# Attention and expert stages of one layer in a single program block, with the router's logits in four column tiles

**Trace summary.** The page is one execution under the profiler, slowest core; times in us unless marked ns, Lnnn a source line. Parts: engine busy times, 40 slices in busy tenths (PEclk is TensorE's granted clock), DMA queues, the critical chain, the costliest instruction groups (busy, mean ns, idle before and its releaser), DMA issues.

```text
span 690.9 us, 13079 instructions
## 1 busy us (share of the span) xinstructions
PE 643.7 (93%) x3644; PEld 521.9 (76%) x3644; DVE 573.7 (83%) x933; ACT 395.8 (57%) x568; POOL 346.7 (50%) x434
## 2 busy tenths in 40 slices
PE   3799999999999997999999999999999999999890
PEld 2466656666566624999999999999999999999880
DVE  5378899999999885887889989989899899895773
ACT  4577788878788773112265565565665665654100
POOL 5367878877787640064223534633435424212544
PEclk9999999999999999999999999999999999999995
DMA  6463444343443610302979999999999999963767
GB/s 205 130 199 108 130 129 131 115 141 116 145 129 117 221 64 28 127 1 65 253 226 308 290 305 285 288 305 294 285 298 297 297 294 288 296 207 104 248 210 273
DMA packets 90846, 137.34 MB, mean 199 GB/s; under 512 B 11096, under 2 KB 51032, under 8 KB 90816
## 3 DMA queue, kind: packets, MB, share of 16 engines
q1 hardware_dynamic: 83456, 112.84, 53.1%
q0 software_dynamic: 7360, 24.12, 10.5%
HBM read 99.70 MB, written 20.97 MB: 175 GB/s over the span
## 4 chain that ended last, share of the span: by engine, by line
PE 54%; DVE 4%; DMA 1%; issue 1%; POOL 0%; ACT 0%; POOLq 0%; DVEq 0%; ACTq 0%
PE ps_h L1404 12%; PE ps_h L1405 12%; PE ps_h L1406 12%; PE ps_y L1421 6%; PE ps_y L1422 6%; PE ps_y L1423 6%; DMA xt<-ys 1%; DVE x L1324 1%; PE ps_y L1431 1%; DVE x_lo L1147 1%; DVE g_f L1160 0%; DVE g_hi L1165 0%; DVE top_i L1198 0%; DVE xt L50 0%; DVE g_lo L1167 0%
## 5 line engine op out<-in xcount | busy, mean ns | idle before, releaser
L1404 PE MATMUL ps_h<-x_hi,w_hi 128*128 128x256 f32 x744 | 210.6, 283 | 2.0 <-DVE x_lo L1147 2.0
L1405 PE MATMUL ps_h<-x_lo,w_hi 128*128 128x256 f32 x744 | 210.1, 282 | 0.0
L1406 PE MATMUL ps_h<-x_hi,w_lo 128*128 128x256 f32 x744 | 209.2, 281 | 0.0
L1404 PEld LDWEIGHTS ps_h<-x_hi,w_hi 128*128 128x128 f32 x744 | 134.4, 181 | 3.8 <-DVE x_lo L1147 2.2
L1405 PEld LDWEIGHTS ps_h<-x_lo,w_hi 128*128 128x128 f32 x744 | 134.2, 180 | 1.2
L1406 PEld LDWEIGHTS ps_h<-x_hi,w_lo 128*128 128x128 f32 x744 | 134.9, 181 | 0.0
L683 PE MATMUL ps_o<-probs,v_t 128*128 128x512 f32 x256 | 120.1, 593 | 0.0
L1013 POOL DMA_INDIRECT ys<-y_sb,slots_out x46 | 50.5, 1099 | 88.2 <-ACT y_sb L1089 74.2
L524 DVE TENSOR_REDUCE qmax<-ps_max 128x2 fp32r<-128x1024 f32 x64 | 78.3, 1224 | 17.1 <-PE ps_max L639 14.8
L86 DVE TENSOR_TENSOR w_lo<-w_f,w_hi 128x1408 fp32r<-128x1408 f32 x50 | 79.0, 1617 | 1.1 <-ACT w_hi L75 0.3
L1078 ACT ACTIVATE silu<-ps_h 128x256 f32<-128x256 f32 (+1 forms) x93 | 33.7, 371 | 78.7 <-PE ps_h L1406 77.7
(11 more groups left out here) (148 smaller groups left out, 1182.3 us busy)
## 6 DMA issues: line engine op xcount, KB each, us to landing
w_f<-in_L_ffn_w_dram SPq DMA_DIRECT2D x46, 704.0 KB, 4.3
w_f<-in_L_ffn_w_dram SPq DMA_DIRECT2D x23, 512.0 KB, 4.8
xt<-x_rows SPq DMA_DIRECT2D x184, 64.0 KB
xd<-in_x_dram SPq DMA_DIRECT2D x64, 128.0 KB, 2.6
kd<-in_ctx_dram SPq DMA_DIRECT2D x64, 128.0 KB, 2.6
xt<-ys SPq DMA_DIRECT2D x12, 512.0 KB, 5.7
w_f<-in_L_ffn_w_dram SPq DMA_DIRECT2D x23, 192.0 KB, 5.9
k_rows<-in_ctx_dram SPq DMA_DIRECT2D x64, 64.0 KB, 2.0
```

Source lines behind the costliest of these rows:

```text
L1404: nc.tensor.matmul(acc, hi[:, c, cols], x_hi[b][:, c, :], start=c == 0, stop=False)
L1405: nc.tensor.matmul(acc, hi[:, c, cols], x_lo[b][:, c, :], start=False, stop=False)
L1406: last = nc.tensor.matmul(acc, lo[:, c, cols], x_hi[b][:, c, :], start=False, stop=c == KC - 1)
```

**Timings so far.**

| what | value |
|---|---|
| time, median of 3 runs | 691.85 us (691.64 to 692.53) |
| time of the profiled execution | 692.92 us |
| span of the profiled execution, first to last instruction | 690.9 us |
| TensorE busy, of the span | 643.7 us (93%) |
| VectorE busy | 573.7 us (83%) |
| ScalarE busy | 395.8 us (57%) |
| GpSimd busy | 346.7 us (50%) |
| mean granted clock of TensorE | 0.985 |

**Reference program.**

```python
x = x + _L0_xcond_ref(_layernorm(x, axis=-1), ctx_2048, ctx_2048, itok_B_779_1933)
x = x + _L0_ffn_ref(_layernorm(x, axis=-1), gate_w, w1, w2, w3, sw1, sw2, sw3)
...
scores = jax.nn.sigmoid(xt @ gate_w.T)                       # the logits, [2048, 8]
top_scores, top_idx = jax.lax.top_k(scores, TOP_K)           # two of eight
top_scores = top_scores / (jnp.sum(top_scores, axis=-1, keepdims=True) + 1e-20) * ROUTED_SCALE
combine = jnp.sum(jax.nn.one_hot(top_idx, E) * top_scores[..., None], axis=1)
h, u = einsum('td,edh->eth', xt, w1), einsum('td,edh->eth', xt, w3)
routed = einsum('etd,te->td', einsum('eth,ehd->etd', silu(h) * u, w2), combine)
shared = silu(xt @ sw1) * (xt @ sw3) @ sw2
return routed + shared
```

**Patch.** Both stages are now in one program block, so each engine goes on from its attention work to its expert work behind semaphores alone. The logits no longer accumulate over the four parts of the inner dimension: each part's product goes to 32 partitions of its own, and the turn, now a matmul with a matrix of ones and zeros, sums the four. Logits of 12 tiles come first, those of the last four between the second and third column block of the first shared group; scores are taken of 12 tiles and then of four. The last two tiles of the normalised input are turned by TensorE and no longer by DMA and VectorE. The last residual sum goes from GpSimd to VectorE, the low half of the shared downward weights from VectorE to GpSimd, and the rounding of the hidden values of the five early shared groups from VectorE to ScalarE. The steps that make the table of slots are spread among the products of the first shared groups. The diff, cut to its core:

```diff
-def split_low(nc, weights, part, p, made):
+def split_low(nc, weights, part, p, made, eng):
...
-        nc.vector.tensor_tensor(lo[:, :, :], f[:, :, :], hi[:, :, :].bitcast(F32), ALU.subtract).then_inc(made, 1)
+        eng.tensor_tensor(lo[:, :, :], f[:, :, :], hi[:, :, :].bitcast(F32), ALU.subtract).then_inc(made, 1)
...
-        for t in range(NT - 4, NT):
-            store(t, t % 2, 2 if t == NT - 1 else t % 2)
-        sp.wait_ge(xhat_stored, 16 * NT)
+        for t in range(NT - 4, NT - 2):
+            store(t, t % 2, t % 2)
+        for t, b in ((NT - 2, 2), (NT - 1, 0)):
+            sp.wait_ge(xhat_made, t + 1)
+            sp.dma_start(xn_rows[bass.ts(t, P), :], x_hat[b][:, :]).then_inc(last_stored, 16)
...
-        add_attention(NT - 1)
         tile_sigma(NT - 1, calls + 3)
+        pool.wait_ge(whi_made, 4)
+        split_low(nc, weights, 2, 0, lower_split, nc.gpsimd)
...
+        weights_high(1)
         step(NT - 1, 0, 1)
-        weights_high(1)
-        step(NT - 1, 1, 1)
-        numerators(NT - 1, 1)
-        weights_high(2)
-        tile_norm(NT - 2, 0)
-
-        def logits(q):
-            act.wait_ge(logits_ready, q + 1)
-            nc.scalar.activation(logits_t[:, bass.ts(q, L)], ps_max[0:E, q % 2, :], ACT.Copy).then_inc(logits_made, 1)
-
-        logits(0)
-        tile_copy(NT - 3)
-        tile_norm(NT - 1, 2)
-        tile_copy(NT - 2)
-        for q in range(1, dims["early_logits"]):
-            logits(q)
-        tile_copy(NT - 1)
+        keep["act"] = {"step": step, "numerators": numerators, "tile_norm": tile_norm, "tile_copy": tile_copy,
+                       "weights_high": weights_high}
 
     @block.vector
     def _(dve):
         nc.vector.memset(zeros_f[:, :], 0.0).then_inc(consts_made, 1)
         nc.vector.memset(ones_f[:, :], 1.0)
+        nc.vector.memset(gate_t[:, :, :], 0.0)
         for b in range(2):
...
+        nc.vector.tensor_reduce(gate_sum[:, :], ident[:, :].rearrange("p (c e) -> p e c", c=KC)[:, 0:E, :], AX.X, ALU.add)
...
+        def add_last():
+
+            dve.wait_ge(x1_landed, 32)
+            dve.wait_ge(attn_made, NT)
+            nc.vector.tensor_tensor(x1[:, NT - 1, :], x1[:, NT - 1, :], attn[:, :], ALU.add).then_inc(x1_last, 1)
+            dve.wait_ge(x1_last, 1)
...
-            split_low(nc, weights, part, 0, wlo_made)
+            split_low(nc, weights, part, 0, wlo_made, nc.vector)
...
+        weights_low(0)
         step(NT - 1, 0, 1, NT // 2 - 1)
-        weights_low(0)
-        step(NT - 1, 1, 1, NT // 2 - 1)
-        turn_sums(NT - 1, 1)
-        normalize(NT - 1)
         weights_low(1)
-        tile_turn(NT - 3, 1)
-        tile_stats(NT - 1)
-        tile_turn(NT - 2, 0)
-        dve.wait_ge(whi_made, 4)
-        weights_low(2)
-        tile_turn(NT - 1, 1)
+        keep["dve"] = {"step": step, "turn_sums": turn_sums, "normalize": normalize, "add_last": add_last,
+                       "tile_stats": tile_stats, "tile_turn": tile_turn}
...
-        pe.wait_ge(row_made, NH)
-        for q in range(dims["early_logits"]):
-            pe.wait_ge(xt_made, (q + 1) * (L // P))
-            if q >= 2:
-                pe.wait_ge(logits_made, q - 1)
-            for c in range(KC):
-                last = nc.tensor.matmul(ps_max[0:E, q % 2, :], gate_t[:, c, :], xt[:, c, bass.ts(q, L)], start=c == 0,
-                                        stop=c == KC - 1)
-            last.then_inc(logits_ready, 1)
...
+    keep["heads"] = NH
...
-    block = ctx.enter_context(nc.Block("experts"))
...
+        pool.wait_ge(first["weighed"], NH)
...
+    PART = (slice(0, NT - L // P), slice(NT - L // P, NT))
+
+    def early(G):
+
+        return isinstance(G, int) and G < NA
+
...
+        def round_hidden(G, m):
+
+            r = HR[m]
+            act.wait_ge(S["gf_made"], 3 * G + m + 1)
+            if at_least(G, 1):
+                act.wait_ge(S["y_ready"], 2 * G)
+            nc.scalar.activation(g_hi[0:r, m, :], g_f[0:r, m, :], ACT.Copy).then_inc(S["ghi_made"], 1)
+
+        def logits(q):
+            act.wait_ge(S["logits_ready"], q + 1)
+            nc.scalar.activation(logits_t[:, bass.ts(q, L)], ps_l[:, q % 2, :], ACT.Copy).then_inc(S["logits_made"], 1)
+
+        def exponents(n):
+
+            tiles = PART[n]
+            act.wait_ge(S["logits_turned"], n + 1)
+            nc.scalar.activation(e_neg[:, tiles, :],
+                                 ps_r[:, 0, :].rearrange("p (i e) -> p i e", e=E)[:, tiles, :], ACT.Exp,
+                                 scale=-1.0).then_inc(S["exp_made"], 1)
+
+        def take_tile(n):
+            act.wait_ge(S["tile_turned"], n + 1)
+            nc.scalar.activation(xt[:, :, bass.ts(NT - 2 + n, P)], ps_y[n][:, :].rearrange("p (c t) -> p c t", c=KC),
+                                 ACT.Copy).then_inc(first["xt"], 1)
+
...
-        for s in range(-NA, 2 - NA):
-            split_x(s, s % 2)
-
-        for n, q in enumerate(range(dims["early_logits"], T // L)):
-            act.wait_ge(S["logits_ready"], n + 1)
-            nc.scalar.activation(logits_t[:, bass.ts(q, L)], ps_y[n % 2][0:E, :], ACT.Copy).then_inc(S["logits_made"], 1)
-        act.wait_ge(S["logits_turned"], 1)
-        nc.scalar.activation(e_neg[:, :, :], ps_r[:, 0, :].rearrange("p (i e) -> p i e", e=E), ACT.Exp,
-                             scale=-1.0).then_inc(S["exp_made"], 1)
-        for m in range(MH):
-            gate(0, m)
+        head = keep["act"]
+        act.wait_ge(first["k_low"], NH)
+        act.wait_ge(first["q_low"], NH)
+        split_x(-NA, -NA % 2)
+        head["step"](NT - 1, 1, 1)
+        head["weights_high"](2)
+        head["numerators"](NT - 1, 1)
+        head["tile_norm"](NT - 2, 2)
+        for q in range(3):
+            logits(q)
+        split_x(1 - NA, (1 - NA) % 2)
+        head["tile_norm"](NT - 1, 0)
+        head["tile_copy"](NT - 3)
+        exponents(0)
+        take_tile(0)
+        take_tile(1)
+        gate(0, 0)
+        round_hidden(0, 0)
+        gate(0, 1)
+        logits(3)
+        round_hidden(0, 1)
+        gate(0, 2)
+        round_hidden(0, 2)
+        exponents(1)
...
+            if early(G + 1):
+                round_hidden(G + 1, 0)
...
-            if at_most(G, LAST - 1):
-                gate(G + 1, 1)
-                gate(G + 1, 2)
+            for m in range(1, 3):
+                if at_most(G, LAST - 1):
+                    gate(G + 1, m)
+                if early(G + 1):
+                    round_hidden(G + 1, m)
...
+        def hidden_low(G, m):
+
+            r = HR[m]
+            dve.wait_ge(S["ghi_made"], 3 * G + m + 1)
+            if at_least(G, 1):
+                dve.wait_ge(S["y_ready"], 2 * G)
+            nc.vector.tensor_tensor(g_lo[0:r, m, :], g_f[0:r, m, :], g_hi[0:r, m, :].bitcast(F32),
+                                    ALU.subtract).then_inc(S["glo_made"], 1)
...
-        def scores():
-
-            dve.wait_ge(S["exp_made"], 1)
-            nc.vector.tensor_scalar(e_neg[:, :, :], e_neg[:, :, :], 1.0, None, ALU.add).then_inc(S["score_step"], 1)
-            dve.wait_ge(S["score_step"], 1)
-            nc.vector.reciprocal(score[:, :, :], e_neg[:, :, :]).then_inc(S["score_step"], 1)
-            dve.wait_ge(S["score_step"], 2)
-            for i in range(NT):
+            split_low(nc, weights, 2, p, S["lower_lo_made"], nc.vector)
+
+        def scores(n):
...
+            nc.vector.reciprocal(score[:, tiles, :], e_neg[:, tiles, :]).then_inc(S["score_step"], 1)
+            dve.wait_ge(S["score_step"], 4 * n + 2)
+            for i in range(tiles.start, tiles.stop):
...
-        def places():
-
...
+        def expert_starts():
+
...
+            if n == 0:
+                dve.wait_ge(first["xn"], 16 * (NT - 2))
+                dve.wait_ge(first["xn_last"], 32)
+                dve.wait_ge(first["pad"], 32)
+                dve.wait_ge(first["xt"], NT)
...
+        def early_hidden(s, p, G):
+
+            hidden_product(G + 1, 0)
+            if G == 0:
+                slot_weights()
+            if G == 2:
+                read_table()
+            add_x1(s)
+            hidden_low(G + 1, 0)
+            if routed(s + 2):
+                turn(s + 2, 0, p)
+            split_x(s + 2, p)
+            if G == 0:
+                expert_starts()
+            hidden_product(G + 1, 1)
+            if G == 0:
+                slot_places()
+            if G == 1:
+                place_entries(3)
+                place_entries(4)
+            hidden_low(G + 1, 1)
+            hidden_product(G + 1, 2)
+            if G == 0:
+                place_entries(0)
+            if G == 1:
+                place_entries(5)
+            hidden_low(G + 1, 2)
+            if G == 0:
+                place_entries(1)
+                place_entries(2)
+            if G == 1:
+                place_entries(6)
+                place_entries(7)
+
         def step(s, p, h):
             G = NA + s
             if at_least(s, -2) and at_most(s, NX - 2):
@@ -1335,16 +1431,13 @@
```

(192 more changed lines are left out.)

68 lines of the change are left out of this document (31 added, 37 removed).

**Forecast.** TensorE was taken to set the pace: 691.85 us less 21.6 between attention and first group, plus 7 of needed work, 1.5 of waits and 0.5 for the table, gives 679.3; predicted 679 us, range 675 to 684.

**Effect.** New time over old: 1.0069, so slower.

The changed kernel takes 695.73 us (median of 10 runs, 694.26 to 700.11), the kernel before 691.63 us (median of 10, 690.41 to 693.98). The ratio is 1.0069, with a 95% interval of 1.0047 to 1.0092: slower by 0.7%, where 679 us was forecast. The profiled execution took 695.42 us.

What follows compares the result with a forecast made beforehand.

Steps and rivals of the forecast that it cites:

- the products and the boundary: Between attention and first shared group: 4.44 us boundary and 0.68 us wait go; side-by-side logit products cost about 4 us.
- The eight transposes: Before the first shared group, turning the last two input tiles on TensorE adds about 1.8 us.
- first step: Between attention and second shared group: 7 us of needed TensorE work before the groups, 1.5 us of returning waits.
- I count 1.5 us of waits: TensorE's waits around the first shared group, mostly covered by its first block (2.85 us) and first turns.
- near 267: Start of the second shared group on TensorE, in us of trace, some 13 us earlier than 280.26.
- The turns: The 16 turns of logits on TensorE before the shared groups stay at about 1.2 us.
- second step: In the shared groups, making the table of slots competes for VectorE and costs perhaps 0.5 us.
- the forecast sum: Whole kernel: 691.85 - 21.6 + 7 + 1.5 + 0.5 gives 679.3 us.
- The way to the other side: Column tiles run in series, later table delays first routed groups over 5 us; end 694 us; slower given 0.04.
- The premise that TensorE hardly waits: From the first shared group until the end TensorE hardly waits, so the cut from the 21.6 us before should move the end.

**Why the prediction was wrong.**

**The main cause.** The changed kernel is slower than the one before because groups two to four of the shared expert take 50.67 us in place of 42.08, which is more than the 6.74 us that were won ahead of group two. VectorE's work on the table of slots, which used to be partly done before the second group began, now stands in one queue with the hidden values of these groups, and TensorE waits for both. That this queue costs the time is shown from two sides. With the same work in another order on VectorE, and TensorE's sums of the table's entries behind it, the stretch fell to 46.29 us and the kernel to 692.81. With 0.28 to 1.20 us more on VectorE for each block (the rounding put back from ScalarE) it rose to 53.42 us and the kernel to 701.2. A second loss stands ahead of it: TensorE waited 6.35 us and worked at the lower clock before the first group. With that gap alone taken away the kernel took 690.5 us; with both, 685.87, faster than before.

**Right: the products and the boundary.** The forecast took it that the wait at the boundary of the blocks (4.44 us) goes and that four column tiles run side by side, 4 us for all logits. A set of four took 0.96 us at the full clock against 4 x 0.87 us in series, and the wait at the boundary is gone. The eight transposes were put at 1.8 us and took 1.19. The Trainium skill (TensorE: Matmul & The Clock Gate, Part 3: Packing small matmuls) gives three column tiles a gain of 2.38, or 0.79 for each tile; four gave 3.6 here (3.49 / 0.96), or 0.91 for each. What stood behind the 4.44 us was overlooked: before, TensorE went on at 263.79, and ScalarE's copy of the last input tile had ended only at 263.48.

```profile
262.85 0.63 ACT L422 ACTIVATE xt<-x_turned 128x512 f32<-128x512 f32 x1 [2.88 <-DVE x_turned L50]
```

So all but 0.3 us of this wait passed while ScalarE still had work of the attention stage. That work is still there after the change; what went is that TensorE must stand for it.

**Wrong, first step: "I count 1.5 us of waits", the second group "near 267".** It began at 274.37. The forecast saw that weight splits now share VectorE with the tail of attention, but took the last normalised tile to come about as late as before (257.58), and TensorE's own work to cover it. It came at 262.33, and a nearer wait was overlooked: the third set of logits needs the first one's copy, and on ScalarE this copy stands behind a tile that VectorE turns late. This wait alone was 6.35 us. From 256 to 262 us the granted clock was 0.50, which the sum did not have (about 1.2 us on the first block and 1 us on the third set of logits). The forecast's own rows held a sign of it: behind the wait at the boundary four logit products took 5.02 us, 1.25 each in place of 0.87, and the granted clock of that time was 0.71. The turns were put at 1.2 us for 16; the first 12 took 2.74 us and the last four 0.95. Each is now a product over 128 rows, which the trace shows as two records in place of one.

**Wrong, second step: the table "competes with the shared groups on VectorE, for perhaps 0.5 us".** The forecast gave no working for this term, and the stretch in which it lies grew by 8.6 us. A busy share would not have shown it: after the change VectorE was busy 37.13 of 50.67 us there, and still TensorE waited 1.95 us for low halves and 2.96 us for entries (0.34 us before). Behind the waits a column block ran at a granted clock of 0.61, 4.42 us in place of 2.90. Another 1.1 us are turns and counts that moved into this stretch, and the remaining 1.4 us are spread over it. These parts are read from the trace, not run one by one. After the reordering 4.2 us of the 8.6 are left: a wait of 1.44 us, a granted clock of 0.71 in the 5.8 us behind it, and the same turns and counts. The first step is some 7.4 and the second some 8.1 of the 16.4 us between the forecast sum, 679.3, and 695.73; each is more than the 4.1 us by which the kernel got slower.

**The way to the other side** named in the forecast, with an end at 694 us, had the column tiles run in series and a later table delay the first routed groups by over 5 us. That its time lies close to the measured one is chance: the tiles ran side by side, and the table cost its time in the shared groups. The premise that TensorE hardly waits from the first group on holds for groups two to four before (41.74 us busy of 42.08); behind them it stands some 19 of 368.56 us, in both kernels alike.

**What to carry to other kernels.**

When the boundary between two stages goes, the engine that was waited for at the boundary doesn't get faster: follow each wait of the leading engine into the queues of the others, in program order, and ask what stands ahead of the instruction that releases it. A busy share of 73% on a helper engine says nothing of a burst in which one short, urgent instruction stands behind 3.3 us of less urgent work, as the low half at 292.15 us did; put urgent work first, and look at what the later work then delays. And a gain that doesn't show may be hidden by two losses: here each was sized by a run without it, and a third run without both.

**What the runs showed of the hardware.**

**The lower clock came without a long wait.** In the kernel in which TensorE does two column blocks ahead of the turns, and no longer waits 6.35 us ahead of the first group, it waited only 0.44 and 0.69 us around the turns and transposes. Yet the granted clock was 0.57 in the five microseconds from 260 on; in the five before it was 1.00. That kernel's TensorE timeline and the stretch:

```profile
257.51 2.74 PE L1543 MATMUL ps_r<-gate_sum,x_rows 128*128 128x8 f32 x24
260.10 0.71 PE L1551 MATMUL ps_y<-ident,x_hat 128*128 128x128 f32 x4
261.25 1.13 PE L1551 MATMUL ps_y<-ident,x_hat 128*128 128x128 f32 x4 [0.44 <-ACT x_hat L416]
263.07 1.93 PE L1533 MATMUL ps_l<-xt,gate_t 128*32 128x512 f32 x8 [0.69 <-ACT xt L1090]
```

```profile
260.00:265.00 5.00, 3.87 (x20) 1.62 (x19) 3.56 (x25) 4.22 (x7) 4.84 (x10) 0.57 0.14 52
```

What came before the fall was some 2.6 us of turns of 8 columns, then transposes of 128 with the short waits; the last set of logits then took 1.93 us in place of 0.96. That these small products are the reason is not shown: no run left them out.

**VectorE is held while GpSimd works.** In the changed kernel the low half of a hidden block took 1.33 us at 293.68, while GpSimd made an entry of the table (1.39 us from 293.34 on), against 0.42 us at 292.15, when GpSimd stood. The Trainium skill (SBUF — State Buffer, SBUF: two separate sides) says that these two engines share a port pair which one instruction holds to its end; the trace agrees, since the longer instruction ended at 295.01, 0.28 us behind GpSimd's.
